# A graph network's node pass, its segment scans and its set-up, rearranged on one core

**Profile.** One profiled execution on the slowest core, in us unless ns is written; L12 is line 12 of the kernel. 1 busy time (PEld: TensorE's weight loads), 2 busy tenths in 40 slices (PEclk: granted clock), 3 DMA queues, 4 the chain that ended last, 5 costly groups with the idle time before them and its releaser, 6 DMA issues. The chain is left out here.

```text
span 6163.6 us, 70318 instructions
## 1 busy us (share of the span) xinstructions
PE 4053.6 (66%) x13096; PEld 2023.0 (33%) x13096; DVE 4204.0 (68%) x6515; ACT 2686.9 (44%) x4808; POOL 4179.7 (68%) x3983
## 2 busy tenths in 40 slices
PE   0029999508888759997997898799978871113221
PEld 0015555304444434443443444344434430001110
DVE  4769999509999957776776777677756655556431
ACT  1347777406666635554554555444433332220000
POOL 4778888874444457765775777577657767774777
PEclk9999999859999969998999999999989995555555
DMA  4876665305555544443443444355445652323331
GB/s 137 289 256 220 226 203 188 106 10 182 183 181 181 183 127 124 121 121 98 122 120 104 116 122 123 107 139 141 132 109 145 150 133 75 80 77 96 99 97 53
DMA packets 689524, 843.32 MB, mean 137 GB/s; under 512 B 171078, under 2 KB 327213, under 8 KB 689396
## 3 DMA queue, kind: packets, MB, share of 16 engines
q1 hardware_dynamic: 556664, 715.00, 35.3%
q0 software_dynamic: 129648, 125.85, 10.9%
q10 hardware_dynamic: 3084, 1.14, 0.1%
HBM read 420.11 MB, written 425.30 MB: 137 GB/s over the span
## 5 line engine op out<-in xcount | busy, mean ns | idle before, releaser
L418 POOL DMA_INDIRECT step_g<-f_rows,lab_i x1568 | 1562.4, 996 | 666.9 <-issue 470.4
L799 POOL DMA_INDIRECT nd_g<-h_and_label,src_i x392 | 395.6, 1009 | 462.6 <-ACT sgn_t L1028 354.8
L1487 DVE COPY_PREDICATED step_p_m<-step_mask,step_wb 128x512 f32<-128x512 uint8 x588 | 412.2, 701 | 351.7 <-ACT step_wb L1434 311.2
L1395 PE MATMUL step_p_w<-step_gT,wT 128*128 128x512 f32 x1176 | 609.6, 600 | 6.2 <-ACT step_wb L1434 6.2
L790 POOL DMA_INDIRECT h_and_label<-slot,lab_at x392 | 523.3, 1335 | 127.3 <-issue 123.8
L776 POOL DMA_INDIRECT nd_xg<-in_x,dst_i x392 | 478.9, 1222 | 190.4 <-issue 119.1
L2037 POOL DMA_INDIRECT out<-attend_o,last_i x392 | 409.3, 1044 | 178.9 <-issue 118.9
L418 POOL DMA_INDIRECT typed_g<-h_rows,lab_i x392 | 403.3, 1029 | 186.5 <-issue 119.2
L1103 DVE SCALAR_TENSOR_TENSOR nd_pre<-nd_p_n,bias,nd_rg 128x512 f32<-128x512 f32 x392 | 292.7, 747 | 306.7 <-ACT nd_rg L975 262.0
L418 POOL DMA_INDIRECT logits_g<-h_rows,lab_i x392 | 371.7, 948 | 152.9 <-issue 119.2
L1434 ACT ACTIVATE step_wb<-step_p_w,bias 128x512 f32<-128x512 f32 x588 | 400.9, 682 | 131.5 <-PE step_p_w L1395 131.5
(11 more groups left out here) (281 smaller groups left out, 9873.9 us busy)
## 6 DMA issues: line engine op xcount, KB each, us to landing
f_rows<-nd_ro SPq DMA_DIRECT2D x294, 256.0 KB, 2.0
h_rows<-nd_cen SPq DMA_DIRECT2D x98, 512.0 KB
step_mask<-masks SPq DMA_DIRECT2D x392, 128.0 KB
step_fT<-f_turned SPq DMA_DIRECT2D x196, 256.0 KB
f_turned<-step_fn SPq DMA_DIRECT2D x147, 256.0 KB, 2.1
f_rows<-step_rows SPq DMA_DIRECT2D x147, 256.0 KB
h_and_label<-nd_hx SPq DMA_DIRECT2D x49, 528.0 KB
f_rows<-nd_h SPq DMA_DIRECT2D x49, 512.0 KB, 3.1
```

Source lines behind the costliest of these rows:

```text
L418: nc.gpsimd.indirect_dma_start(out=g[:, c % RING, j, :], out_offset=None, in_=table, in_offset=bass.IndirectOffsetOnAxis(ap=idx[:, 8 * c + ...
L799: nc.gpsimd.indirect_dma_start(out=g[:, c % 2, j, :], out_offset=None, in_=m.ht, in_offset=bass.IndirectOffsetOnAxis(ap=m.src_i[:, 8 * c + ...
L1395: pe.matmul(p_w[:], lhsT=m.wT[:, WK + k, :], rhs=gT[:, h], start=True, stop=True).then_inc(s_w, 1)
L1487: nc.vector.copy_predicated(p_m[h][:], mask[:, h, k], wb[:, k - 1]).then_inc(s_sel, 1)
```

**Old kernel.**

| What | Value |
|---|---|
| measured time, median of 3 | 6162.02 us (6157.03 to 6166.02) |
| the profiled execution: its own time, span | 6165.41 us, 6163.6 us |
| busy share of the span: PE, DVE, ACT, POOL | 66%, 68%, 44%, 68% |
| first load of the node pass issued | 82.59 us |
| gathers of x, 83 to 400 us | 211 in 317 us |
| gathers of x, 400 to 712 us | 185 in 312 us |
| node pass, 1400 to 2050 us | 34 chunks summed; VectorE's mean idle before any of its groups is small: 28.4 us before the largest |
| gathers in the four rounds: count, busy, idle before | 1568, 1562.4 us, 666.9 us |
| gathers in the typed round: count, busy, idle before | 392, 403.3 us, 186.5 us |

**Reference program.**

```python
h = relu(layernorm(x)); x = x + segment_sum(h[src] * edge_weight[:, None], dst, N)
h = relu(layernorm(x)); x = x + L1(h)   # four GRU steps; messages W[edge_type_4] applied to f[src], summed by dst
h = relu(layernorm(x)); x = x + L2(h)   # W_node by node_type_2, then W_msg by edge_type_3, summed by dst
h = relu(layernorm(x)); x = x + L3(h)   # attention: softmax over the edges of each dst, weighted sum
```

**Patch.** Four parts. In the node pass GpSimd gathers x for 25 chunks only, then writes the labels as soon as the norming's stores have landed, and gathers the other 24 chunks of x between the gathers of h. The summing begins at pair 24 instead of 30; x of the destinations is no longer turned, copied and stored beforehand and loaded again, but turned into PSUM in the pair that sums it, and added from there. Every scan covers 128 lanes at once, the second half from zero; then the last column of the first half is added to the second half's edges that go on with the same destination (a seventh mask says which). Set-up loads the indices by 96 rows and the rests on GpSimd's queue, orders the work after them anew, and loads the weights by 24 transfers instead of 65.

```diff
-TURN = 30
+TURN = 24
+SUMMED = TURN + (C + 1) // 2 + 1
+X_EARLY = 25
@@ set_up
-        N_EDGE, N_LATE, N_WEIGHTS = 9, 6, 65
+        N_WEIGHTS = 24
 ...
-            eng.dma_start(to[0:full], ins[name][0:full * L].rearrange("(r j) -> r j", j=L)).then_inc(s, 16)
+            eng.dma_start(to[0:WIDE], ins[name][0:WIDE * L].rearrange("(r j) -> r j", j=L)).then_inc(s, 16)
@@ scan_chunk (the rounds)
-    ch.then(nc.vector.tensor_tensor_scan(out[0:D], gate[0:D], rows[0:D], first, ALU.mult, ALU.add))
-    ch.then(nc.vector.tensor_copy(carry[D:P, :], out[0:D, L - 1:L]))
-    ch.then(nc.vector.tensor_tensor_scan(out[D:P], gate[D:P], rows[D:P], carry[D:P, :], ALU.mult, ALU.add))
-    ch.then(nc.vector.tensor_copy(carry[0:D, :], out[D:P, L - 1:L]))
+    ch.then(nc.vector.tensor_tensor_scan(out, gate, rows, carry[:, 0:1], ALU.mult, ALU.add))
+    ch.then(nc.vector.tensor_copy(carry[D:P, 1:2], out[0:D, L - 1:L]))
+    ch.then(nc.vector.scalar_tensor_tensor(out=out[D:P], in0=goes_on[D:P], scalar=carry[D:P, 1:2], in1=out[D:P],
+                                           op0=ALU.mult, op1=ALU.add))
+    ch.then(nc.vector.tensor_copy(carry[0:D, 0:1], out[D:P, L - 1:L]))
@@ nodes_and_sum, GpSimd
+            for c in range(X_EARLY):
+                if c >= RING:
+                    stored_x(c - RING)
+                gather_x(c)
                 if c >= 1:
                     store_x(c - 1)
 ...
+            begun, stored = X_EARLY, X_EARLY
             for c in range(C):
 ...
+                due = min(C, max(c + 4, X_EARLY + (c + 1) * (C - X_EARLY) // C))
+                for k in range(stored, begun):
+                    stored_x(k)
+                stored = begun
+                for k in range(begun, due):
+                    gather_x(k)
+                gather_h(c)
+                for k in range(begun, due):
+                    store_x(k)
+                begun = due
@@ nodes_and_sum, VectorE
+            def add_x0(c, b):
 ...
+                    dve.wait_ge(s_x0t, c + 1)
 ...
-                    nc.vector.tensor_tensor(x1T[:, b], tot[:], x0T[:, b], ALU.add).then_inc(s_x1, 1)
+                    nc.vector.tensor_tensor(x1T[:, b], tot[:], p_in[:], ALU.add).then_inc(s_x1, 1)
@@ graph_round: the masks of a chunk, five rows instead of four
-                        sp.dma_start(mask[u * D:(u + 1) * D, h], row_bytes(m.m8, 0, 4, j, u)).then_inc(s_mask[h], 16)
+                        sp.dma_start(mask[u * D:(u + 1) * D, h], row_bytes(m.m8, 0, 5, j, u)).then_inc(s_mask[h], 16)
```

More of the change, by code:

```diff
@@ L222, in set_up @@
         s_fill = sem("su_fill")
-        s_edges = sem("su_edges")
+        s_idx = sem("su_index_rows")
+        s_idx_rest = sem("su_index_rests")
+        s_more = sem("su_other_rows")
+        s_more_rest = sem("su_other_rests")
+        s_lab_rest = sem("su_label_rest")
         s_w = sem("su_weights")
+        s_wfill = sem("su_weights_cleared")
         s_id = sem("su_ident")
@@ L237, in set_up @@
         full = E // L
+        WIDE = 96
         rest = E - full * L
         block = ctx.enter_context(nc.Block())
-        N_EDGE, N_LATE, N_WEIGHTS = 9, 6, 65
+        N_WEIGHTS = 24
         def load_weights(eng, u):
             rows = slice(u * D, (u + 1) * D)
[L244 to L248, removed]
+            stack = "k d e -> d k e"
+            eng.dma_start(raw_w[rows, HR:HR + 3, rows], ins["L1_gnn_w_hh"].rearrange("(k d) e -> d k e", k=3)).then_inc(s_w, 16)
+            eng.dma_start(raw_w[rows, IR:IR + 3, rows], ins["L1_gnn_w_ih"].rearrange("(k d) e -> d k e", k=3)).then_inc(s_w, 16)
+            eng.dma_start(raw_w[rows, WK:WK + 4, rows], ins["L1_gnn_W"].rearrange(stack)).then_inc(s_w, 16)
@@ L256, in load_weights @@
[L256 to L262, removed]
@@ L263, in load_weights, with load_bias @@
-            eng.dma_start(m.bias[rows, B_3:B_3 + 1], ins["L3_gnn_bias"].rearrange(col, o=1)).then_inc(s_w, 16)
+            eng.dma_start(m.w_node[rows, :, rows], ins["L2_gnn_W_node"].rearrange(stack)).then_inc(s_w, 16)
+            eng.dma_start(m.w_top[rows, :, rows], ins["L2_gnn_W_msg"][:, 0:D].rearrange(stack)).then_inc(s_w, 16)
+            eng.dma_start(m.w_bot[u * 32:(u + 1) * 32, :, rows], ins["L2_gnn_W_msg"][:, D:D + 32].rearrange(stack)).then_inc(s_w, 16)
+        def load_bias(eng, row, count, vector):
+            eng.dma_start(bias_rows[row:row + count], vector.unsqueeze(1).to_broadcast([count, 2, D])).then_inc(s_w, 16)
@@ L274, in _ @@
             sp.wait_ge(s_fill, 1)
[L275 to L279, removed]
+            load_rows(sp, raw[:, DST], "dst", s_idx)
+            sp.dma_start(raw[0:WIDE, NEXT], dst[1:WIDE * L + 1].rearrange("(r j) -> r j", j=L)).then_inc(s_idx, 16)
+            sp.dma_start(raw[1:WIDE + 1, PREV], dst[L - 1:(WIDE + 1) * L - 1].rearrange("(r j) -> r j", j=L)).then_inc(s_more, 16)
+            load_rows(sp, raw[:, ET3], "edge_type_3", s_more)
+            sp.wait_ge(s_wfill, 1)
             load_weights(sp, 0)
+            load_biases(sp)
             sp.wait_ge(s_u8, 1)
-            sp.dma_start(m.m8.rearrange("a (r j) -> r a j", j=L), u8[:]).then_inc(s_out, 16)
-            sp.wait_ge(s_out, 16)
+            masks = m.m8.rearrange("a (r j) -> r a j", j=L)
+            sp.dma_start(masks[0:WIDE], u8[0:WIDE]).then_inc(s_out, 16)
+            sp.dma_start(masks[WIDE:R], u8[WIDE:R]).then_inc(s_out, 16)
+            sp.wait_ge(s_out, 32)
         @block.scalar
@@ L287, in _ @@
             act.wait_ge(s_fill, 1)
[L288 to L291, removed]
+            load_rows(act, raw[:, SRC], "src", s_idx)
+            load_rows(act, raw[:, ET4], "edge_type_4", s_more)
+            load_rows(act, ewf[:], "edge_weight", s_more)
             v = ins["node_type_2"]
-            act.dma_start(nt_rows[:], v[0:groups * 1024].rearrange("(g n) -> g n", n=1024)).then_inc(s_lab, 16)
-            act.dma_start(nt[0:part], v[groups * 1024:N].rearrange("(p j) -> p j", j=8)).then_inc(s_lab, 16)
+            act.dma_start(nt_rows[0:WIDE], v[0:WIDE * 1024].rearrange("(g n) -> g n", n=1024)).then_inc(s_lab, 16)
+            act.wait_ge(s_wfill, 1)
             load_weights(act, 1)
@@ L301, in _ @@
         def _(pool):
-            nc.gpsimd.memset(m.ident[:], 0.0).then_inc(s_id, 1)
+            dst = ins["dst"]
+            pool.wait_ge(s_fill, 1)
+            load_rest(pool, raw[:, DST], "dst", s_idx_rest)
+            load_rest(pool, raw[:, SRC], "src", s_idx_rest)
+            pool.dma_start(raw[WIDE:full, NEXT], dst[WIDE * L + 1:full * L + 1].rearrange("(o j) -> o j", o=1)).then_inc(s_idx_rest, 16)
+            pool.dma_start(raw[full:full + 1, NEXT, 0:rest - 1], dst[full * L + 1:E].rearrange("(o j) -> o j", o=1)).then_inc(s_idx_rest, 16)
@@ new lines, in _ @@
+            load_rest(pool, raw[:, ET4], "edge_type_4", s_more_rest)
+            load_rest(pool, raw[:, ET3], "edge_type_3", s_more_rest)
+            load_rest(pool, ewf[:], "edge_weight", s_more_rest)
+            v = ins["node_type_2"]
+            pool.dma_start(nt_rows[WIDE:groups], v[WIDE * 1024:groups * 1024].rearrange("(o n) -> o n", o=1)).then_inc(s_lab_rest, 16)
+            pool.dma_start(nt[0:part], v[groups * 1024:N].rearrange("(p j) -> p j", j=8)).then_inc(s_lab_rest, 16)
+            nc.gpsimd.iota(slot_f[:], [[CE, C], [1, 8]], base=0, channel_multiplier=8,
+                           allow_small_or_imprecise_dtypes=True).then_inc(s_id, 1)
@@ L310, in _ @@
[L310 to L316, removed]
@@ L318, in _ @@
         @block.tensor
         def _(pe):
-            pe.wait_ge(s_id, 4)
+            pe.wait_ge(s_id, 2)
             pe.wait_ge(s_flat, 1)
             for a in range(4):
+                if a == 3:
+                    pe.wait_ge(s_more, 64)
+                    pe.wait_ge(s_more_rest, 128)
                 for k in range(4):
@@ L343, in _ @@
         def _(dve):
[L344 to L347, removed]
+            nc.vector.memset(raw[96:R, 0:4, rest - 1:L], int(FAR))
+            nc.vector.memset(raw[96:R, 4:6, rest:L], 0)
+            nc.vector.memset(raw[0:1, PREV, 0:1], int(FAR))
+            nc.vector.memset(ewf[96:R, rest:L], 0.0)
+            nc.vector.memset(nt[:], 0).then_inc(s_fill, 1)
             nc.vector.memset(raw_w[:], 0.0)
@@ L360, in _ @@
             ch.then(ins_)
-            dve.sem_inc(s_fill, 1)
-            dve.wait_ge(s_id, 4)
+            dve.wait_ge(s_id, 2)
             nc.vector.tensor_tensor(m.center[:], m.center[:], m.ident[:], ALU.add)
-            dve.wait_ge(s_edges, 16 * N_EDGE)
-            dve.wait_ge(s_late, 16 * N_LATE)
+            dve.wait_ge(s_idx, 48)
+            dve.wait_ge(s_idx_rest, 96)
+            ch.then(nc.vector.tensor_tensor(m.gn[:], raw[:, DST], raw[:, NEXT], ALU.is_equal))
+            nc.vector.tensor_copy(flat[:, 0], raw[:, SRC])
+            nc.vector.tensor_copy(flat[:, 1], raw[:, DST])
+            nc.vector.scalar_tensor_tensor(out=flat[:, 2], in0=m.gn[:], scalar=FAR, in1=raw[:, DST], op0=ALU.mult,
```

(138 more changed lines are left out.)

151 lines of the change are left out of this document (63 added, 88 removed).

**Forecast.** GpSimd's order was taken to set the node pass's end, the scan's loop through VectorE, TensorE and ScalarE the rounds. 6162 - 145 - 112 - 20 = 5885 us; with somewhat better interleaving 5870 us, range 5780 to 5970.

**After the run.** The edit saved 3.8% of the run time.

The changed kernel takes 5917.91 us (median of 4 runs, 5914.37 to 5957.04) against 6161.85 us before: the ratio is 0.9621, with a 95% interval of 0.9586 to 0.9656. The profiled execution is the longest of its runs, 5957.04 us with a span of 5955.3 us; an execution profiled later, of 5928.4 us with a span of 5926.6 us, stands beside it in the table. Times in the table are in us from the start of the span.

What follows compares the result with a forecast made beforehand.

Steps and rivals of the forecast that it cites:

- The stall and the labels: Node pass: labels begin near 380 us, after 25 chunks of x; first gather of h lands near 1080 us instead of 1376.
- The set-up: Ahead of the node pass: a shorter set-up gives 25 us of the labels' earlier start.
- The pace of the summing: Node pass, summing pairs: 38 us a pair for 25 pairs, 950 us, from 1080 us on.
- 45 us of tail: End of the node pass, behind the 25 summing pairs: 45 us, so that it ends about 2075 us.
- the replaced scan give back: Summing pairs of the node pass: replacing the scan gives back 1 us a pair.
- The rounds: Four rounds: the scan lies in the loop; a second scan of 1.29 us becomes 0.75 us or less, 112 us over 196 chunks.
- the case that the change ends slower: Gathers of x and shared PSUM bank lengthen pairs to some 50 us, rounds meet another bound: 6190 us, chance 0.03.
- The typed round and the attention: Stages behind the four rounds: typed round may give 15 us; attention, bound by its scatters, 5 us.
- a somewhat better interleaving: Unpriced allowance, place not named, that takes the forecast from the summed 5885 us to 5870 us.

**Why the forecast came out right, and which of its terms were off.**

The changed kernel took 5917.91 us where 5870 us was forecast, within the range of 5780 to 5970 us: 244 us were saved of 292 us forecast. The main cause is the order of GpSimd's work in the node pass: with the labels behind 25 chunks of x instead of 49, the other engines stand still for 103 us and not 204 us until h can be gathered, and the summing begins 318 us earlier. With all 49 chunks gathered ahead of the labels again, and the rest of the change kept, the kernel took 6139.1 us, 25 us below before instead of 244. Two more causes add to it. The set-up lets x be loaded 49 us earlier; undoing it cost 61 us. And one scan of 128 lanes with a correction made the four rounds shorter; putting the two scans back cost 79 us. These three losses add up to more than 244 us, since the first one was measured with the summing begun at pair 24, where that order stands still for 313.5 us.

**The stall and the labels: right.** The forecast let the labels begin once the norm's stores land, at 1.84 us a scatter while the other engines run and 1.31 us while they stand still, and had the first gather of h land near 1080 us. The trace shows 1.85 and 1.30 us, and ScalarE's first weighing at 1057 us; the 23 us between are the set-up, of which 25 us had been counted instead of 49.

**The set-up: too small by half.** The forecast counted 25 us for a shorter set-up and gave no working for them. What made it shorter is the shape of the tables' transfers: the changed kernel with tables loaded by 97 rows in one transfer again, and still only 24 transfers for weights and biases, lost 57 us of the 61. Its queues stood for 15 us four times, at 37 GB/s and 0.12 of the transfer engines' time, where tables of 96 rows came in at 171 GB/s and more. The trace of before would have told it: from 13 to 28 us the issue of one small transfer behind those of 97 rows took 15.9 us, while the transfer engines were busy for 0.11 of the time at 38 GB/s.

**The pace of the summing: too fast.** 38 us a pair and 45 us of tail behind 25 pairs were forecast. A pair took 39.1 us in one profile and 40.4 us in another. The forecast named GpSimd's 24 gathers a pair as what might slow it. They weren't the main part: with all x gathered ahead, a pair still took 38.7 us, and when GpSimd no longer waited for the stores of x, 84 us of such waits became 78 us of waits for ScalarE and the time fell by 5 us, within noise. Without the turns of x through the shared PSUM bank a pair took 37.5 us: bank and turns cost 1.3 us, more than the 1 us that the forecast had the replaced scan give back. From the last weighing to the rounds it took 101 us in one profile and 104 us in the other, where 38 + 45 us had been counted; the 45 us had no working, and why this end is longer no run shows.

**The rounds: right in the loop, wrong in what it was worth.** The forecast put the scan into the loop that sets each chunk and multiplied 0.57 us by 196 chunks to 112 us. The loop did become shorter by as much: with half of the gathers left out, the two scans differ by 27 us a round, 0.55 us a chunk. But a round's 392 gathers take GpSimd about 511 us with either scan, 1.30 us each, and TensorE waits for their rows. With the old scan a round took 557 us, with the new one 541 us, and with the new one and half of the gathers 526 us: GpSimd keeps back nearly half of what the shorter loop could give. TensorE's wait for the scan (185.5 us in the four rounds before, 17.8 us after) had turned into a wait for gathered rows (74.2 us before, 179.5 us after); with the two scans put back the waits were 184.7 and 77.1 us. This is the step that failed. The forecast checked TensorE's idle time as the next bound, named another bound of the rounds only for the case that the change ends slower, and left out GpSimd's issue, which the page of before had: 1568 gathers, 1562.4 us busy, and 470.4 us of idle time ahead of them put down to the issue itself, that is 1.30 us each.

**The typed round and the attention** were forecast at 15 and 5 us and gave 11 and 4 us in one profile, 12 and 5 us in the other.

That the total came out within 48 us is in part luck. By the stages of the profile with a span of 5926.6 us, what lies ahead of the rounds gave 152 us where 145 had been forecast, the rounds 67 for 112, the typed round 12 for 15 and the rest 5 for 5: 237 us for 277. The other 15 us of the 292 were taken for a somewhat better interleaving, without a price, and no run shows them. The first stage came out near its forecast although its terms did not: the summing began 23 us earlier than forecast, its pairs took 26 us more (1.1 us in 24 pairs at 39.1 us) and what follows them 18 us more, so that the node pass ended at 2096 us instead of 2075. But the forecast took 2220 us as the end of the pass before, about when GpSimd's last gather of h starts, while the first gather of the rounds started at 2248 us; these 28 us made up for the 21.

What the forecast didn't see is that the pair to begin the summing at was itself mis-set: with the wait for the stores moved, summing from pair 28 took 5845.8 us, 326 us below before. Begun at pair 24, the summing stands still 103 us for its first rows, and at its end GpSimd has nothing to do for 131 us while the last pairs are worked off; at pair 28, with the wait moved, these are 29 and 35 us.

**What to carry to other kernels.**

Price a shorter step in a loop by the distance to the next bound, per engine and per turn of the loop, and include the engine that only issues transfers: its busy time plus its own issue gaps is a bound too. When one engine feeds a loop that begins late, look at both ends, how long the others wait for its first result and how long it is idle after its last; here the start that made both small was the fastest. Where a load is slow at a low DMA share, look at its number of rows: here 96 rows and a rest in a transfer of its own took the place of 97 rows, and 57 us went.

**What the runs showed of the hardware.**

In the rounds a scan of 512 columns took 1.27 us with 128 lanes and 1.27 to 1.29 us with 64. With tables loaded by transfers of 97 rows all transfers together moved 37 GB/s at a DMA share of 0.12, and four issues, two of them of 97 rows, held their queues for 15 us each; with 96 rows and a rest the set-up's tables moved at 171 to 245 GB/s. A gather of 128 rows by GpSimd took 1.30 us with its issue gap, over 1568 of them. A scatter of 128 single values took GpSimd 1.85 us while the other engines ran, at a DMA share of 0.44, and 1.30 us while they stood still, at 0.08.
